# Token rows of a mixture of experts: scattered by slot through DRAM instead of gathered by lists, and the shared chunks regrouped

## The diff under test

The rows of normed tokens go into x_rows by slot, with two indirect writes for each of 16 groups of 128 tokens; a tile is then one plain transfer from x_rows. The matrices and the matmul for the lists go. x_rows has 46 * 128 rows instead of 2048, and is cleared ahead, one part in each of 16 iterations. Nine of the twelve shared chunks stand in a row ahead of the tiles (steps -9 to -1), the other three at steps 4, 7 and 10, and all 16 down products by step 30. The last four pieces of expert weights are split one by one between the chunks. The split of the shared hidden values moves from POOL to ACT and DVE. From tile 16 on, the product t_gu alternates between two PSUM banks. Combines come 2 steps after their fetch.

```diff
+ZERO_CUTS = [NR * n // NG for n in range(NG + 1)]
...
 LAST_FINISH = {
-    1: ("ct0", "ct1"), 2: ("wo0", "wo1"), 3: ("ln_sqrt", "ln_apply"), 5: ("xt0", "xt1"), 6: ("x_high0", "x_high1"), 7: ("logits",),
+    -9: ("ot",), -8: ("ct0", "ct1"), -7: ("wo0", "wo1"), -2: ("ln_sqrt", "ln_apply"), 1: ("xt0", "xt1"), 2: ("x_high0", "x_high1"),
+    3: ("logits",),
 }
...
-    ("shares", 0): (16, 8), ("pos", 0): (16, 11), ("bases", 0): (16, 12), ("experts", 0): (16, 13), ("picked", 0): (16, 15),
-    ("slots", 0): (17, 1), ("hi_hot", 0): (17, 3), ("lo_hot0", 0): (17, 5), ("lo_hot1", 0): (17, 7), ("lo_hot2", 0): (17, 9),
-    ("idx", 0): (18, 0),
+    ("shares", 0): (16, 8), ("pos", 0): (16, 11), ("bases", 0): (16, 12), ("experts", 0): (16, 13), ("picked", 0): (16, 14),
+    ("slots", 0): (16, 15), ("scatter", 0): (17, 8), ("scatter", 1): (17, 12), ("scatter", 2): (18, 0),
 }
 LAST_ROUTING = {
-    8: ("centre",), 9: ("expert_exp",), 10: ("weigh",), 11: ("top0",), 12: ("top1",), 13: ("shares",), 15: ("pos",), 16: ("bases",),
-    17: ("experts",), 18: ("picked",), 19: ("slots",), 20: ("hi_hot",), 21: ("lo_hot0",), 23: ("idx",),
+    4: ("centre",), 5: ("expert_exp",), 6: ("weigh",), 7: ("top0",), 8: ("top1",), 9: ("shares",), 10: ("pos",), 11: ("bases",),
+    12: ("experts",), 13: ("picked",), 14: ("slots",),
 }
-DOWN_AT = {0: (3, 5, 7, 9), 1: (11, 13, 15, 17), 2: (31, 32, 34, 36), 3: (38, 39, 40, 41)}
-LATE_CHUNKS_AT = (-2, -2, -1, -1, 0, 1, 2, 3, 4, 33, 35, 37)
-FETCH_AT = range(34, 34 + NT - TILES)
-COMBINE_LAG = 3
+LEAD = 9
+CHUNKS_AT = (-9, -8, -7, -6, -5, -4, -3, -2, -1, 4, 7, 10)
+SCATTER_AT = {-9: (3, 4), -8: (5,), -7: (6,), -6: (7,), -5: (8,), -4: (9,), -3: (10, 11), 15: (12,), 16: (13,), 17: (14,), 18: (15,)}
+DOWN_AT = {0: (3, 5, 7, 9), 1: (11, 13, 15, 17), 2: (19, 21, 23, 25), 3: (27, 28, 29, 30)}
+FETCH_AT = range(33, 33 + NT - TILES)
+COMBINE_LAG = 2
+GU_FROM = 16
 def after_loop():
-    order = [("w_high", (len(WPIECES) - 1, p)) for p in range(WPIECES[-1])]
-    for k in range(-2, NR + 2):
-        order += [("w_low", (len(WPIECES) - 1, k + 2))] if k + 2 < WPIECES[-1] else []
+    order = []
+    last = len(WPIECES) - 1
+    for k in range(-LEAD, NR + 2):
+        p = k + LEAD
+        order += [("w_high", (last, p))] if p < WPIECES[last] else []
+        for n, at in enumerate(CHUNKS_AT):
+            if at == k:
+                order += [("shared_gate", n), ("shared_up", n)]
+            if at + 1 == k:
+                order.append(("shared_parts", n))
+        order += [("w_low", (last, p))] if p < WPIECES[last] else []
+        order += [(name, NG - 1 if name == "ot" else B - 1) for name in LAST_FINISH.get(k, ())]
+        order += [("scatter", n) for n in SCATTER_AT.get(k, ())]
+        if k == -3:
+            order += [("t_load", j) for j in range(XRING)]
         for kind, j in (("t_gu", k), ("t_ht", k - 1), ("t_xt", k + 2), ("t_y", k - 2)):
             if 0 <= j < NR:
                 order.append((kind, j))
         if XRING <= k + 2 + XRING < NR:
-            order.append(("t_gather", k + 2 + XRING))
-        if k == -1:
-            order.append(("ot", NG - 1))
-        order += [(name, B - 1) for name in LAST_FINISH.get(k, ())]
+            order.append(("t_load", k + 2 + XRING))
...
+        def gu_bank(j):
+            return banks[7] if j >= GU_FROM and j % 2 else banks[0]
...
# SyncE; clear_rows(i) once in each of 16 iterations, load_tile at t_load
-            def store_rows(b):
-                sp.wait_ge(normed_attn, b + 1)
-                sp.dma_start(x_rows[b * S:(b + 1) * S, :].rearrange("(n p) h -> p n h", p=P),
-                             x_sb[:, b * TILES:(b + 1) * TILES, :]).then_inc(rows_stored[int(b == B - 1)], 16)
+            def clear_rows(i):
+                lo, hi = ZERO_CUTS[i - 1:i + 1]
+                sp.dma_start(x_rows[lo * P:hi * P, :].rearrange("(p n) (k h) -> p (n k) h", p=P, k=2),
+                             zero_sb[:, :].unsqueeze(1).broadcast_to([P, 2 * (hi - lo), H // 2])).then_inc(zeroed, 16)
+            def load_tile(j):
+                r = round_of(j)
+                if j in FIRST_TILE:
+                    sp.wait_ge(scattered[r], 32 * TILES * len(ROUNDS[r]))
+                if j == 0:
+                    for w, n in ((0, "q1"), (1, "k1"), (2, "v1")):
+                        sp.wait_ge(ready, TURN[(n, B - 1)] + 1)
+                if j >= XRING:
+                    sp.wait_ge(xt_done, j - XRING + 1)
+                sp.dma_start(x_ring[j % XRING], x_rows[j * P:(j + 1) * P, :]).then_inc(loaded[j % XRING], 16)
...
# TensorE, tile_features: the wait on the DVE product that frees the bank
-                    pe.wait_ge(h_ready, j)
+                    pe.wait_ge(h_ready, j - 1 if j > GU_FROM + 1 else j)
...
# ScalarE, at shared_parts
+            def hidden_first(n):
+                R = frows(FEATURES[n][1])
+                act.wait_ge(up_taken, n + 1)
+                nc.scalar.activation(hid[n][0:R, 0, :], hfull[n % 2][0:R, :], ACT.Copy).then_inc(hid_high, 1)
...
# GpSimd; hidden_parts and gather go
-                nc.gpsimd.tensor_copy(hid[n][0:R, 0, :], hfull[n % 2][0:R, :]).then_inc(hid_high, 1)
-                pool.wait_ge(hid_high, n + 1)
-                nc.gpsimd.tensor_tensor(hid[n][0:R, 1, :], hfull[n % 2][0:R, :], hid[n][0:R, 0, :], ALU.subtract).then_inc(hid_low, 1)
...
-                nc.gpsimd.indirect_dma_start(x_ring[j % XRING], None, x_rows[0:(ROUNDS[r][-1] + 1) * S, :],
-                                             bass.IndirectOffsetOnAxis(ap=idx_sb[:, j:j + 1], axis=0))\
-                    .then_inc(gathered[j % XRING], 16)
+            def scatter(n):
+                r = int(n >= NT - TILES)
+                pool.wait_ge(slots_ready, r + 1)
+                pool.wait_ge(normed_attn, n // TILES + 1)
+                if n == 0:
+                    pool.wait_ge(zeroed, 16 * NG)
+                for k in range(2):
+                    nc.gpsimd.indirect_dma_start(x_rows[0:NR * P, :], bass.IndirectOffsetOnAxis(ap=slot_sb[:, k, n:n + 1], axis=0),
+                                                 x_sb[:, n, :], None).then_inc(scattered[r], 16)
...
# VectorE, at shared_parts
+            def hidden_second(n):
+                R = frows(FEATURES[n][1])
+                dve.wait_ge(hid_high, n + 1)
+                nc.vector.tensor_tensor(hid[n][0:R, 1, :], hfull[n % 2][0:R, :], hid[n][0:R, 0, :], ALU.subtract).then_inc(hid_low, 1)
```

More of the change, by code:

```diff
@@ L76 @@
 NR = sum(TILE_BOUND)
-EARLY_AT = [
-]
-EARLY = len(EARLY_AT)
+ZERO_CUTS = [NR * n // NG for n in range(NG + 1)]
 def round_of(j):
@@ L185, in after_loop @@
         if XRING <= k + 2 + XRING < NR:
-            order.append(("t_gather", k + 2 + XRING))
-        if k == -1:
-            order.append(("ot", NG - 1))
-        order += [(name, B - 1) for name in LAST_FINISH.get(k, ())]
+            order.append(("t_load", k + 2 + XRING))
         order += [(name, 1) for name in LAST_ROUTING.get(k, ())]
-        order += [(part, EARLY + n) for n, at in enumerate(LATE_CHUNKS_AT) if at == k for part in ("shared_gate", "shared_up")]
         order += [("down", b * TILES + t) for b in range(B) for t, at in enumerate(DOWN_AT[b]) if at == k]
@@ L225, in timetable @@
                 put(G + i, LAG + u, name, G)
[L226 to L230, removed]
     return table
@@ L242 @@
 TO_VECTOR = ("memory", "mem0", "mem1", "mem2", "mem3",
-             "wo0", "wo1", "xt0", "xt1", "logits", "maxt", "ot", "pos", "idx")
+             "wo0", "wo1", "xt0", "xt1", "logits", "maxt", "ot", "pos")
 def banked_stage(s):
@@ L313, in build_block @@
         ps_gen = banks[6:8]
-        ps_gate, ps_up, ps_gu = banks[2], banks[3], banks[0]
+        ps_gate, ps_up = banks[2], banks[3]
         ps_ys, ps_y, ps_x, ps_h = (banks[n][:, 0:H] for n in (1, 4, 5, 6))
+        def gu_bank(j):
+            return banks[7] if j >= GU_FROM and j % 2 else banks[0]
         def gen_bank(s):
@@ L384, in build_block @@
         gw_sb = sb("gw_sb", [P, HC, E])
[L385 to L388, removed]
+        route_sb = sb("route_sb", [P, NT + E * E + TILE_BOUND[0] + E])
+        steps, before, tile_no, rank_sb = (
+            route_sb[:, sum(w[:n]):sum(w[:n + 1])] for w in [(NT, E * E, TILE_BOUND[0], E)] for n in range(4))
+        count_sb = sb("count_sb", [P, 2, P], F16)
+        zero_sb = sb("zero_sb", [P, H // 2])
         cw = sb("cw", [P, 2, NT])
         slot_sb = sb("slot_sb", [P, 2, NT], U32)
-        idx_sb = sb("idx_sb", [P, NR], U32)
         expert_sb = sb("expert_sb", [P, NR], I32)
@@ L404, in build_block @@
         tmp, rsmall = rtmp[:, 0:272], rtmp[:, 272:400]
-        hi_hot = rtmp[:, 400:776].bitcast(F16)
         chosen = rtmp[:, 776:776 + E * (NT + 1) // 2].bitcast(F16).rearrange("p (n e) -> p n e", e=E)
         posn = rtmp[:, 848:848 + (NT - TILES + 1) * E].rearrange("p (n e) -> p n e", e=E)
-        lo_hot = [x[:, n, :].bitcast(F16).rearrange("p (k t) -> p k t", t=P) for x in (
```

(94 more changed lines are left out.)

12 lines of the change are left out of this document (removed).

## What the kernel has to compute

```python
# x: (4, 512, 256)
x = layernorm(x + attention(x))     # 16 heads of 16, softmax mixed with linear attention by a gate
t = x.reshape(2048, 256)
scores = softmax(t @ gate_weight.T)                  # 8 experts
topk_w, topk_idx = top_k(scores, 2)                  # shares normalized to sum 1
g = silu(einsum('th,efh->tef', t, w_gate)) * einsum('th,efh->tef', t, w_up)     # F = 176
y = einsum('te,teh->th', cw, einsum('tef,ehf->teh', g, w_down))    # cw: the two shares, else 0
y = y + silu(t @ sw_gate.T) * (t @ sw_up.T) @ sw_down.T            # shared, FS = 352
return layernorm(x + y)
```

## Where the time went without the edit

| | before |
|---|---|
| time, median of 3 runs (lowest to highest) | 519.45 us (517.98 to 522.46) |
| the profiled execution's own time | 516.85 us |
| its span | 514.7 us |
| mean granted TensorE clock | 0.943 |
| busy PE / DVE / ACT / POOL | 442.4 / 363.4 / 307.6 / 240.4 us |
| DMA moved | 45.30 MB in 37039 packets |

### Profiler output for the unedited kernel

One profiled execution on the slowest core, in us unless ns is written; L12 is line 12 of the kernel. 1 busy time (PEld: TensorE's weight loads), 2 busy tenths in 40 slices (PEclk: granted clock), 3 DMA queues, 4 the chain that ended last, 5 costly groups with the idle time before them and its releaser, 6 DMA issues.

```text
span 514.7 us, 8881 instructions
## 1 busy us (share of the span) xinstructions
PE 442.4 (86%) x2690; PEld 237.6 (46%) x2690; DVE 363.4 (71%) x839; ACT 307.6 (60%) x629; POOL 240.4 (47%) x260
## 2 busy tenths in 40 slices
PE   5479899999999999997898888798999999997820
PEld 2225343534445535343334332355687866775610
DVE  1878988677886878987795979273446674445985
ACT  0624798588896788873775868532646455442451
POOL 6128943377154881531120430683753343378752
PEclk9859999999999999999797999799999999998965
DMA  5999090900716407129412230200223344334555
GB/s 195 113 124 288 3 120 6 123 5 12 83 32 91 77 1 91 34 41 174 150 37 79 70 86 2 70 25 31 83 76 94 101 120 111 100 99 117 138 142 182
DMA packets 37039, 45.30 MB, mean 88 GB/s; under 512 B 6155, under 2 KB 32363, under 8 KB 36907
## 3 DMA queue, kind: packets, MB, share of 16 engines
q1 hardware_dynamic: 33251, 34.51, 32.9%
q0 software_dynamic: 3744, 10.23, 8.1%
HBM read 21.72 MB, written 10.22 MB: 62 GB/s over the span
## 4 chain that ended last, share of the span: by engine, by line
PE 59%; DVE 14%; POOL 7%; DMA 6%; ACT 5%; issue 5%; SPq 3%; POOLq 0%; ACTq 0%; DVEq 0%
PE bank L812 8%; PE bank L920 8%; PE bank L855 7%; PE bank L938 7%; PE bank L777 5%; PE bank L880 5%; PE bank L828 3%; PE bank L657 3%; DMA linear<-wguT 3%; DVE mx L1635 2%; PE bank L741 2%; SPq L564 2%; PE bank L652 2%; POOL work L1209 2%; PE bank L840 2%
## 5 line engine op out<-in xcount | busy, mean ns | idle before, releaser
L1635 DVE TENSOR_REDUCE mx<-bank 128x1 f32<-128x512 f32 x256 | 164.4, 682 | 32.4 <-PE bank L920 31.7
L1136 ACT ACTIVATE probs_w<-bank 128x512 f32<-128x512 f32 x256 | 143.5, 598 | 46.8 <-PE bank L938 46.5
L920 PE MATMUL bank<-stack 96*128 96x512 bf16 x256 | 98.3, 398 | 11.8 <-DMA stack<-work 10.4
L938 PE MATMUL bank<-stack 99*128 99x512 bf16 x256 | 97.1, 389 | 13.1 <-ACT probs_w L1136 12.4
L812 PE MATMUL bank<-probs_w,v_sb 128*32 128x512 f32 x512 | 70.8, 626 | 0.0
L920 PEld LDWEIGHTS bank<-stack 96*128 96x128 bf16 x256 | 25.7, 101 | 69.6 <-DVE mx L1635 37.1
L855 PE MATMUL bank<-work,stack 128*128 x276 | 49.5, 316 | 4.5 <-DVE stack L1525 2.7
L1009 ACT ACTIVATE stack<-bank 128x176 f32<-128x176 f32 x46 | 14.6, 317 | 59.0 <-PE bank L855 59.0
L938 PEld LDWEIGHTS bank<-stack 99*128 99x128 bf16 x256 | 24.9, 99 | 52.3 <-ACT probs_w L1136 40.4
L1237 POOL CAST mpart<-mneg 16x128 bf16<-16x128 f32 x16 | 4.5, 280 | 83.0 <-DVE mneg L1311 83.0
L880 PE MATMUL bank<-probs_w,stack 88*128 x276 | 38.4, 276 | 0.9 <-DVE stack L1531 0.9
(11 more groups left out here) (184 smaller groups left out, 806.7 us busy)
## 6 DMA issues: line engine op xcount, KB each, us to landing
stack<-work SPq DMA_DIRECT2D x96, 128.0 KB, 5.6
y_rows<-stack SPq DMA_DIRECT2D x46, 128.0 KB, 2.5
linear<-wguT SPq DMA_DIRECT2D x5, 704.0 KB, 6.2
xT_sb<-xT SPq DMA_DIRECT2D x4, 512.0 KB, 7.7
x_sb<-x SPq DMA_DIRECT2D x1, 2048.0 KB, 15.6
x_rows<-x_sb SPq DMA_DIRECT2D x4, 512.0 KB, 5.4
out<-x_sb SPq DMA_DIRECT2D x16, 128.0 KB, 3.1
linear<-wdT SPq DMA_DIRECT2D x1, 1408.0 KB
```

The lines of the kernel that those rows point to most:

```text
L920: nc.tensor.matmul(banks[max_bank(n)][:, :], qk[0:KS, 0, i % RING, h, t * P:(t + 1) * P], qk[0:KS, 1, i % RING, h, :], start=True, stop=Tr ...
L938: nc.tensor.matmul(banks[bank][:, :], qk[0:KS + 3, 1, j % RING, h, t * P:(t + 1) * P], qk[0:KS + 3, 0, j % RING, h, :], start=True, stop=T ...
L1136: nc.scalar.activation(probs[:, n % 8, :], banks[score_bank(n)][:, :], ACT.Exp, scale=SCALE)\
L1635: nc.vector.tensor_reduce(mx[:, i % 2, h * TILES + t:h * TILES + t + 1], banks[max_bank(n)][:, :], AX_X, ALU.max)\
```

## On the chip

The kernel now needs 0.91% more time.

| | before | after |
|---|---|---|
| time, median of 20 runs (lowest to highest) | 519.26 us (514.59 to 523.09) | 523.37 us (520.34 to 527.52) |
| ratio of after to before, 95% interval | | 1.0091 [1.0061, 1.0121] |
| the profiled execution's own time | 516.85 us | 523.21 us |
| its span | 514.7 us | 521.4 us |
| busy PE / DVE / ACT / POOL | 442.4 / 363.4 / 307.6 / 240.4 us | 444.2 / 361.8 / 314.7 / 206.3 us |

The change made the kernel slower by 0.9 per cent, 4.1 us between the medians. The spans differ by more, 6.7 us, mainly since the profiled execution of before is 2.4 us under its median; both traces are good for the places, less so for the last 2 us.

A forecast was written before the change was run, and what follows sets the result against it. After attention the kernel was taken to be bound by TensorE, so only gaps could be saved. The terms summed as 3.5 + 4.5 + 3 + 1 - 2 = 10 us gained, giving 509.5 us, range 500 to 521.

The forecast's parts named there:

- The clearing of x_rows lies under attention and should cost nothing.: Under attention: clearing x_rows was given no cost in the sum.
- The writes by slot: Before the first tile: 24 indirect writes, some 30 us on GpSimd, mostly covered by the nine chunks; 2 us taken off.
- The front: Ahead of the first silu: moving four weight splits between the chunks should save 3.5 us; second chunk started at 332.04.
- the lists' matmul: The matmul for the lists, which the change removes: about 1 us gained.
- The waits of the gate and up product on VectorE: These 2.7 us waits and smaller neighbours, relieved by a second bank and earlier down products: 3 us gained.
- The down product behind GpSimd: Down product waiting 2.6 us for GpSimd's split behind indirect reads, then a slow next product: 4.5 us gained together.
- The premise that TensorE sets the time up to the last tile's store: After attention: TensorE almost never idle from about 332 to 493.8 us, so only gaps between its work can be saved.
- The prediction's strongest other case: Late writes idle TensorE some 15 us before the first tile, 24 fetches delay combines: about 527 us; slower by over 1%, 0.15.

## Review

### Why the prediction was wrong

Forecast were 509.5 us (500 to 521), a gain of 10 us; measured were 523.37 us against 519.26, a loss of 4.1 us (ratio 1.0091, interval 1.0061 to 1.0121).

**The step that failed: "The clearing of x_rows lies under attention and should cost nothing."** This is the main cause of the measured slowdown. The 16 clearing transfers put alone into the kernel before took it from 519.16 to 524.47 us, ratio 1.0095 [1.0064, 1.0127], as much as the whole change; taken out of the changed kernel they left 518.97 us, 0.9966 [0.9930, 1.0002]. For the zero the prediction gave no reason but the place. The bytes do fit: from 55 to 300 us the mean DMA share rose only from 0.39 to 0.44. But SyncE issues all its transfers one after another, and the clears stand ahead of some that something waits for. Small ones carry the maxima: a clear takes 0.60 us to issue, those behind it are issued 0.9 us later in all, and TensorE waited for them twice (0.76 and 0.80 us, before not at all), though once issued they landed about as fast as before, in a median of 1.8 us against 1.7. The others are weights, for which ScalarE waited 11.9 us instead of 9.1, with the exponentials in order behind it; the clears alone in the kernel before raised it to 12.1 us, but without them the changed kernel still waited 10.5, so that between half and all of this increase is theirs. The first of these loads landed 2.6 us behind the transfer ahead of it, with the clear in between, instead of 1.8 us. The Trainium skill, in "DMA: Bandwidth & Descriptors", section "Queues, rings and completion order", says that each DMA engine consumes the descriptors of one queue in the order of its ring; the landing of these weights agrees with it, while the delay of the maxima shows in SyncE's issuing. Whether the clears would cost less from another engine's queue was not run.

**The writes by slot were sized too low: 2 us, and they cost about 4.7.** That 24 writes take some 30 us in a row was right (0.96 us and 0.30 us of issue each). Overlooked was that GpSimd meets other work in between: the slots were ready at 320.95 us, but the first write began at 324.64 us, after a sum for an earlier group of heads, and a second such sum made a break from 332.2 to 336.3 us. So the rows landed at 362.0 us, the first tile's load took 2.07 us more, TensorE stood idle for 2.94 us, and the chunk behind it ran mostly at the lower clock, 4.07 instead of 2.59 us. With half of the writes both went, the stretch from the end of attention to the first tile's product became 4.7 us shorter, and the kernel took 519.71 us, ratio 0.9983 [0.9941, 1.0026].

**The front: 3.5 us forecast for taking the splits of weights from ahead of the first silu, 3.1 gained in place.** From the last eviction of attention to the second chunk it was 6.6 us and is 3.5. But the steps that finish the last batch's attention now stand in this stretch too, and the writes' wait; from the last exponential to tile 12 the changed kernel took 1.8 us more for the same work. No run separates the 1 us forecast for the lists' matmul.

**The waits of the gate and up product on VectorE: 3 us forecast, 4.3 gained, between tiles 12 and 31.** The mechanism, a second bank and earlier down products, was right; the down products between the tiles did most of it. With the same second bank but the down products put back late, the 19 tiles took 41.0 us, against 37.9 with them and 42.2 before.

**The down product behind GpSimd: 4.5 us forecast; the wait went, but the gain was lost by moving the late work.** The change takes three chunks and eight down products from behind tile 31 to places ahead of it. With them put back, and all else as changed, it took 51.4 us from tile 31, the first of the last batch, to the last product, against 54.97 us for the same work before: 3.5 us less. Where the late work is gone TensorE has only 2.0 us of work per tile there, while each step needs 2.5 us of VectorE (a tile's three operations and a combine) and 2.5 us of GpSimd (two fetches), and the same work took 2.2 us more than before. Halving the fetches gave 521.24 us, 1.0017 [0.9982, 1.0052], and left the pace at VectorE's 2.5 us. The premise that TensorE sets the time up to the last tile's store did not hold before the change either: there the chain of waits already runs over VectorE from 480.60 to 492.27 us.

```profile
480.60 0.42 DVE x_sb L1511
481.02 0.40 DVE x_sb L1539
...
491.96 0.32 DVE stack L1531
492.27 0.24 issue
492.51 0.86 PE bank L880 x6
```

The prediction's strongest other case had both costs, late writes and fetches that hold back combines; both came, but with 2.94 us of idle time at the front instead of 15.

With the clears gone and half of the writes and of the fetches left out together the kernel took 507.87 to 516.31 us in four runs (median 515.25, before 519.16), too few for a firm number. In the profiled execution of that kernel, what follows attention was 5.9 us shorter than before for the same work, where 12 us were forecast: 1.1 us up to tile 12 (forecast 3.5 and 1), 4.3 to tile 31 (3), 0.5 behind it (4.5). So even without the three costs the rest was forecast about twice too high, at the front by 3.4 us and at the end, where VectorE sets the pace, by 4.0. Its attention was 3.8 us longer than in the execution of before, without clears; the cause of that is open.

### What to carry to other kernels

Bytes that fit into idle DMA time need not be free when the engine that issues them also issues small transfers on the path: look for who waits for the next transfer of that engine, and count its time to issue, not the mean DMA share. Work that fills gaps is worth something only once; before moving it, ask which engine sets the pace at the place that it leaves (here VectorE and GpSimd, both at 2.5 us a step). A row of indirect transfers takes as long as GpSimd needs to issue them, plus whatever else GpSimd must do in between; take its start from its order of work, not from when the indices are ready.

### What the runs showed of the hardware

An indirect write of 128 rows of 1 KB takes GpSimd about as long as an indirect read: 0.96 us and 0.30 us of issue against 0.95 and 0.30. Issuing a plain transfer took SyncE mostly 0.5 to 0.6 us, 0.60 us for a clear of 384 KB and 1.87 us for three transfers of 4 KB; the clear, in pieces of 512 bytes, landed a median of 3.5 us after its issue. A stop of TensorE of 2.94 us in the changed kernel was followed by a fall of the granted clock to 0.50, the level of 1.2 GHz, as two windows of that trace show (start and end; length; busy time and instructions of PE, PEld, DVE, ACT and POOL; granted clock; DMA share; GB/s):

```profile
364.60:365.50 0.90, 0.90 (x6) 0.50 (x5) 0.42 (x1) 0.89 (x2) 0.23 (x1) 1.00 0.84 268
365.60:368.60 3.00, 3.00 (x9) 1.43 (x8) 0.64 (x1) 1.81 (x2) 0.00 (x0) 0.50 0.31 96
```

The twelve matmuls behind the stop took 4.07 us instead of 2.59, which made the stop half as dear again.
